# Two stacked graph-attention layers: products on unsplit float32 operands instead of three fp32r passes

## The diff under test

The eight products run on the float32 tiles themselves: `three_passes` becomes `product`, one float32 matmul for each 128-deep product. The high and low tiles go, and with them the second write of each operand: xT, v0 and p0T are now copied by ScalarE alone, g, x1T and oT by VectorE alone. q and k are still split and stacked by DMA. The weights other than Wq and Wk of layer 0 arrive transposed, so the setup no longer transposes or splits them. The order strings change: masks and exponentials go in pairs, s0 follows scores:4, xT precedes transpose:7, x1_plus follows neg:3. Heads are numbered so that scores 0 to 3 each need a different quarter of the stacks (before, scores 0, 2, 4 and 6 did).

```diff
 TENSOR_ORDER = """
 scores:2 x1T transpose:2 attend_last r
-scores:3 q
-scores:4 transpose:3 s0
+scores:3 q transpose:3
+scores:4 s0
 scores:5 k transpose:4 v0 transpose:5
 scores:6 y p0T
-scores:7 transpose:6 transpose:7 xT attend_first a0
+scores:7 transpose:6 xT transpose:7 attend_first a0
 """
 SCALAR_ORDER = """
-copy:0
-exp:0 g copy:1 x1T
+copy:0 exp:0 copy:1
 exp:1
-exp:2 q copy:2 r copy:3
-exp:3 oT p0 k copy:4 v0
-exp:4 copy:5
-exp:5 p0T xT copy:6
-exp:6 copy:7
-exp:7
+exp:2 copy:2 r q exp:3 copy:3 p0
+exp:4 k copy:4 v0
+exp:5 copy:5 p0T xT
+exp:6 copy:6 exp:7 copy:7
 """
 VECTOR_ORDER = """
 copy:0
-mask:0 stats0 rsum
-mask:1 norm0 v1 g x1T
-mask:2 rows copy:1
-mask:3 q oT copy:2 copy:3
-mask:4 p0m copy:4 k
-mask:5 copy:5 v0 copy:6
-mask:6 h1 p0T stats1
-mask:7 copy:7 xT h0
+mask:0 stats0 mask:1 rsum
+norm0 copy:1 g v1 x1T rows
+mask:2 mask:3 copy:2 oT q copy:3
+mask:4 mask:5 p0m k copy:4 copy:5
+mask:6 mask:7 h1 stats1 copy:6 copy:7 h0
 """
 GPSIMD_ORDER = """
 neg:0 rstd0
-neg:1 x1_plus rsum_wide x_plus
-neg:2
-neg:3
-neg:4 oT_lo
+neg:1 rsum_wide x_plus
+neg:2 neg:3 x1_plus
+neg:4
...
+TRANSPOSED = ("L0_gnn_Wv_w", "L1_gnn_Wq", "L1_gnn_Wk", "L1_gnn_Wv", "L1_gnn_Wo")
...
-            def three_passes(dst, lhs, rhs, lhs_cols, rhs_cols=slice(0, D)):
-
-                terms = [(lhs[a][:, k, lhs_cols], rhs[b][:, k, rhs_cols]) for k in range(C) for a, b in ((0, 0), (0, 1), (1, 0))]
-                for n, (left, right) in enumerate(terms):
-                    mm = nc.tensor.matmul(dst, left, right, start=(n == 0), stop=(n == len(terms) - 1))
+            def product(dst, lhs, rhs, lhs_cols):
+
+                for k in range(C):
+                    mm = nc.tensor.matmul(dst, lhs[:, k, lhs_cols], rhs[:, k, :], start=(k == 0), stop=(k == C - 1))
                 return mm
...
-                    if s % 2 == 0:
-                        pe.wait_ge(stacked[t.parity][s // 2], t.count_of_parity(4 * 16))
-
+                    group, r = divmod(s, PER_GROUP)
+                    if group == 0:
+                        pe.wait_ge(stacked[t.parity][r], t.count_of_parity(4 * 16))
...
 # the same in g, v0, q, s0, k, v1, y
-                    pe.wait_ge(v0_lo_done, front.count())
-                    pe.wait_ge(p0T_lo_done, front.count())
+                    pe.wait_ge(v0_done, front.count())
+                    pe.wait_ge(p0T_done, front.count())
                     if tail.started:
                         pe.wait_ge(h1_done, tail.count(C))
                     for c in range(C):
-                        mm = three_passes(a0_ps[:, c, :], (p0T_hi, p0T_lo), (v0_hi, v0_lo), slice(c * P, (c + 1) * P))
+                        mm = product(a0_ps[:, c, :], p0T_sb, v0_sb, slice(c * P, (c + 1) * P))
...
-                    nc.scalar.copy(xT_hi[:], xT_ps[:]).then_inc(xT_hi_done, 1)
+                    nc.scalar.copy(xT_sb[:], xT_ps[:]).then_inc(xT_done, 1)
...
-                    lo_biased(front, g_lo, g_ps, g_hi, g_bias, g_hi_done, g_lo_done)
+                    for a in range(C):
+                        nc.vector.tensor_scalar(g_sb[:, a, :], g_ps[:, a, :], g_bias[:, a:a + 1], None, ALU.add).then_inc(g_done, 1)
...
-                    dve.wait_ge(x1T_hi_done, mid.count())
-                    lo_part(x1T_lo[:], x1T_ps[:], x1T_hi[:]).then_inc(x1T_lo_done, 1)
+                    dve.wait_ge(x1T_full, mid.count())
+                    if t.started:
+                        dve.wait_ge(v1_full, t.count())
+                    nc.vector.tensor_copy(x1T_sb[:], x1T_ps[:]).then_inc(x1T_done, 1)
```

More of the change, by code:

```diff
@@ L96 @@
 """
-SETUP = ("m0", "biases", "wv0", "wq1", "wk1", "wv1", "wo1", "out_bias")
-SPLIT = tuple(name for name in SETUP if name not in ("biases", "out_bias"))
 TENSOR_FILL = {
     -3: "xT setup:m0 setup:biases",
-    -2: "g setup:wv0 s0 v0 setup:wq1 p0T xT a0",
-    -1: "g setup:wk1 x1T setup:wv1 setup:wo1 q s0 k v0 setup:out_bias p0T xT a0",
+    -2: "g s0 v0 p0T xT a0",
+    -1: "g x1T q s0 k v0 setup:out_bias p0T xT a0",
 }
 SCALAR_FILL = {
-    -3: "xT setup:m0",
-    -2: "g setup:wv0 p0 v0 p0T setup:wq1 xT",
-    -1: "g setup:wk1 x1T setup:wv1 q setup:wo1 p0 k v0 p0T xT",
+    -3: "setup:m0 xT",
+    -2: "p0 v0 p0T xT",
+    -1: "q p0 k v0 p0T xT",
 }
 VECTOR_FILL = {
-    -3: "xT setup:m0 setup:biases",
-    -2: "g setup:wv0 rows p0m v0 p0T setup:wq1 xT h0",
-    -1: "stats0 norm0 g setup:wk1 x1T rows setup:wv1 q setup:wo1 p0m k v0 p0T setup:out_bias xT h0",
+    -3: "setup:biases",
+    -2: "g rows p0m h0",
+    -1: "stats0 norm0 g x1T rows q p0m k setup:out_bias h0",
 }
+TRANSPOSED = ("L0_gnn_Wv_w", "L1_gnn_Wq", "L1_gnn_Wk", "L1_gnn_Wv", "L1_gnn_Wo")
 class Graph:
@@ L164, in sem @@
             return ctx.enter_context(nc.semaphore(name))
[L167 to L171, removed]
+        by_chunks = lambda w: w.rearrange("(c p) d -> p c d", p=P)
+        wq0_sb, wk0_sb = sb("wq0_sb", [C, D]), sb("wk0_sb", [C, D])
+        m0_sb = sb("m0_sb", [C, D])
+        wv0T, wq1T, wk1T, wv1T, wo1T = (sb(n, [C, D]) for n in ("wv0T", "wq1T", "wk1T", "wv1T", "wo1T"))
         ident = sb("ident", [P])
@@ L184, in build @@
         x_plus = sb("x_plus", [C, D])
[L185 to L187 removed]
+        xT_sb = sb("xT_sb", [C, N])
+        g_sb = sb("g_sb", [C, N])
+        v0_sb = sb("v0_sb", [C, D])
         row_dot = sb("row_dot", [C])
@@ L247, in build @@
         ident_zero, consts_made = sem("ident_zero"), sem("consts_made")
-        setup_ps_full, setup_hi, setup_copied = sem("setup_ps_full"), sem("setup_hi"), sem("setup_copied")
+        m0_full, biases_full, out_bias_full = (sem(n + "_full") for n in ("m0", "biases", "out_bias"))
+        m0_copied, biases_copied, out_bias_made = sem("m0_copied"), sem("biases_copied"), sem("out_bias_made")
         xT_full, g_full, v0_full, s0_full, p0T_full, a0_full = (sem(n + "_full") for n in ("xT", "g", "v0", "s0", "p0T", "a0"))
@@ L252, in build @@
         score_full, pT_full, oT_full, r_full, y_full = (sem(n + "_full") for n in ("score", "pT", "oT", "r", "y"))
[L254 to L257, removed]
+        xT_done, g_done, v0_done = (sem(n + "_done") for n in ("xT", "g", "v0"))
+        row_dot_done, row_bias_done, p0_done, p0m_done, rsum0_done, p0T_done, h0_done = (
+            sem(n + "_done") for n in ("row_dot", "row_bias", "p0", "p0m", "rsum0", "p0T", "h0"))
         x_plus_done, x1_done, x1_plus_done = sem("x_plus_done"), sem("x1_done"), sem("x1_plus_done")
-        x1T_hi_done, x1T_lo_done, q_hi_done, q_lo_done, k_hi_done, k_lo_done, v1_done = (
-            sem(n + "_done") for n in ("x1T_hi", "x1T_lo", "q_hi", "q_lo", "k_hi", "k_lo", "v1"))
+        x1T_done, q_done, k_done, v1_done = (sem(n + "_done") for n in ("x1T", "q", "k", "v1"))
+        q_hi_done, k_hi_done = sem("q_hi_done"), sem("k_hi_done")
+        f32 = lambda ap: ap.bitcast(F32)
         masked_done, neg_max_done, probs_done = sem("masked_done"), sem("neg_max_done"), sem("probs_done")
@@ L263, in build @@
         rsum_wide_done = sem("rsum_wide_done")
-        rsum_done, r_done, oT_done, oT_hi_done, oT_lo_done, h1_done = (
-            sem(n + "_done") for n in ("rsum", "r", "oT", "oT_hi", "oT_lo", "h1"))
+        rsum_done, r_done, oT_done, h1_done = (sem(n + "_done") for n in ("rsum", "r", "oT", "h1"))
         stats_done, mean_var_done, var_eps_done, rstd_done = (
@@ L285, in build, with once @@
         block = ctx.enter_context(nc.Block())
-        setup_ps = {"m0": work[0], "biases": work[2], "wv0": score_ps[0], "wq1": score_ps[1], "wk1": pT_ps[0], "wv1": pT_ps[1],
-                    "wo1": oT_ps, "out_bias": score_ps[0]}
+        m0_ps, biases_ps, out_bias_ps = work[0], work[2], score_ps[0]
         def order_of(t, steady, fill={}):
             return (fill.get(t.offset, steady) if t.peeled else steady).split()
-        def wait_setup(eng, g, name):
+        def once(eng, g, semaphore, value):
             if g.peeled and g.offset == 0:
-                eng.wait_ge(setup_copied, SETUP.index(name) + 1)
+                eng.wait_ge(semaphore, value)
         FIRST_LOOPED, PAIRS = 1, (B - 4) // 2
@@ L335, in load_layer1 @@
             def load_layer1():
[L336 to L339, removed]
+                for tile, w in ((wq1T, wq1), (wk1T, wk1), (wv1T, wv1), (wo1T, wo1)):
+                    sp.dma_start(tile[:], by_chunks(w)).then_inc(layer1_landed, 16)
                 with nc.allow_non_contiguous_dma(reason="a few hundred bias values, once"):
-                    sp.dma_start(bv1_col[:], bv1.rearrange("(c p) -> p c", p=P)).then_inc(layer1_landed, 16)
+                    for tile, b in ((bv1_col, bv1), (bq1_col, bq1), (bk1_col, bk1)):
+                        sp.dma_start(tile[:], b.rearrange("(c p) -> p c", p=P)).then_inc(layer1_landed, 16)
                     sp.dma_start(bo1_row[:], bo1.rearrange("(a d) -> a d", a=1).to_broadcast([P, D])).then_inc(layer1_landed, 16)
-                    for tile, b in ((bq1_col, bq1), (bk1_col, bk1)):
-                        for r in range(PER_GROUP):
```

(161 more changed lines are left out.)

54 lines of the change are left out of this document (24 added, 30 removed).

## The computation

```python
def L0(x, adj):                       # one head
    q, k, v = x @ Wq.T + bq, x @ Wk.T + bk, x @ Wv.T + bv
    w = adj * exp(q @ k.T)
    return (w / w.sum(2, keepdims=True)) @ v

def L1(x, adj):                       # 8 heads of 32
    q, k, v = (x @ W.T + b split into heads)
    s = (q @ k.T) * 32 ** -0.5 * (adj + adj)
    ctx = softmax(s) @ v              # heads joined again
    return ctx @ Wo.T + bo

x = layernorm(x + L0(x, adj))
x = layernorm(x + L1(x, adj))
```

## Where the time went without the edit

| What | Value |
|---|---|
| median of 3 runs | 752.31 us |
| profiled execution, its span | 753.6 us |
| PE (TensorE matmul) busy | 703.3 us, 93%, 6192 instructions |
| DVE (VectorE) busy | 645.7 us, 86% |
| ACT (ScalarE) busy | 563.9 us, 75% |
| POOL (GpSimd) busy | 318.5 us, 42% |
| chain that ended last | PE 42%, DVE 17%, ACT 13%, issue 13%, POOL 11% |
| largest part of that chain | PE work L491 (the three passes), 20% |
| mean granted TensorE clock | 0.989 |

### One profiled run, no edit

The page is one execution under the profiler, slowest core; times in us unless marked ns, Lnnn a source line. Parts: engine busy times, 40 slices in busy tenths (PEclk is TensorE's granted clock), DMA queues, the critical chain, the costliest instruction groups (busy, mean ns, idle before and its releaser), DMA issues.

```text
span 753.6 us, 22516 instructions
## 1 busy us (share of the span) xinstructions
PE 703.3 (93%) x6192; PEld 635.2 (84%) x6192; DVE 645.7 (86%) x2289; ACT 563.9 (75%) x1677; POOL 318.5 (42%) x711
## 2 busy tenths in 40 slices
PE   6789999999999999999999999999999999999783
PEld 6778898888889988888898888889888888988661
DVE  1788989999998999999899999989999999999761
ACT  2457888777778887777878777788878778788672
POOL 1123533454454345545434454543445454344433
PEclk9999999999999999999999999999999999999997
DMA  5166555546665454666555456655545665554440
GB/s 167 43 155 155 130 136 142 138 130 162 167 156 127 129 138 130 155 167 163 129 126 138 130 149 167 167 127 132 138 130 141 167 167 131 133 139 100 122 117 29
DMA packets 79445, 103.06 MB, mean 137 GB/s; under 512 B 11840, under 2 KB 46656, under 8 KB 79424
## 3 DMA queue, kind: packets, MB, share of 16 engines
q1 hardware_dynamic: 78608, 102.28, 53.7%
q10 hardware_dynamic: 816, 0.53, 0.2%
HBM read 27.27 MB, written 8.39 MB: 47 GB/s over the span
## 4 chain that ended last, share of the span: by engine, by line
PE 42%; DVE 17%; ACT 13%; issue 13%; POOL 11%; DMA 1%; SPq 1%; POOLq 1%; DVEq 1%; ACTq 0%
PE work L491 20%; PE pT_ps L500 7%; ACT probs L725 5%; POOL rstd L411 5%; PE oT_ps L570 4%; DVE masked L853 4%; DVE x L974 4%; PE work L500 4%; PE score_ps L587 3%; POOL out L423 3%; PE work L646 3%; ACT pT L732 2%; ACT parts L769 1%; ACT p L779 1%; DVE p0T_lo L834 1%
## 5 line engine op out<-in xcount | busy, mean ns | idle before, releaser
L725 ACT ACTIVATE probs<-masked,neg_max 128x256 f32<-128x256 f32 x512 | 257.2, 509 | 81.8 <-POOL neg_max L431 61.6
L431 POOL TENSOR_SCALAR neg_max<-row_max 128x2 f32<-128x2 f32 x256 | 56.1, 219 | 369.5 <-DVE row_max L853 362.2
L853 DVE CUSTOM_DVE_ANT_0 masked<-score_ps,adj_heads 128x256 f32<-128x256 f32 x512 | 195.2, 419 | 10.1 <-PE score_ps L587 6.1
L500 PE MATMUL pT_ps<-ident,probs 128*128 128x128 f32 x1024 | 149.6, 273 | 1.8 <-ACT probs L725 1.0
L500 PEld LDWEIGHTS pT_ps<-ident,probs 128*128 128x128 f32 x1024 | 116.8, 140 | 4.9 <-issue 1.2
L587 PE MATMUL score_ps<-stacks 128*128 128x256 f32 x512 | 113.6, 304 | 2.8 <-DMA stacks<-parts 2.7
L732 ACT COPY pT<-pT_ps 128x512 f32<-128x512 f32 x192 | 114.2, 595 | 2.6 <-PE pT_ps L500 2.5
L725 ACT ACTIVATION_READ_ACCUMULATOR probs<-masked,neg_max 128x1 f32 x512 | 100.0, 195 | 0.0
L587 PEld LDWEIGHTS score_ps<-stacks 128*128 128x128 f32 x512 | 78.4, 191 | 3.7 <-DMA stacks<-parts 2.5
L500 PE MATMUL work<-ident,x 128*128 128x128 f32 x256 | 47.6, 289 | 27.4 <-DVE x L974 22.0
L570 PE MATMUL oT_ps<-pT,v 128*32 128x256 f32 x1024 | 69.2, 388 | 0.7 <-ACT pT L732 0.7
(11 more groups left out here) (130 smaller groups left out, 2215.1 us busy)
## 6 DMA issues: line engine op xcount, KB each, us to landing
stacks<-parts SPq DMA_DIRECT2D x512, 128.0 KB, 2.3
x<-in_x SPq DMA_DIRECT2D x32, 256.0 KB, 2.8
adj_front<-in_adj SPq DMA_DIRECT2D x32, 256.0 KB, 3.0
adj_heads<-in_adj SPq DMA_DIRECT2D x32, 256.0 KB, 3.4
out_x<-out SPq DMA_DIRECT2D x32, 256.0 KB, 2.3
wk_sb<-in_L_gnn_Wk_w ACTq DMA_DIRECT2D x1, 256.0 KB, 4.0
wq_sb<-in_L_gnn_Wq_w SPq DMA_DIRECT2D x1, 256.0 KB, 4.3
wv_sb<-in_L_gnn_Wv_w ACTq DMA_DIRECT2D x1, 256.0 KB, 5.1
```

What stands on the lines that cost most here:

```text
L431: nc.gpsimd.tensor_scalar(neg_max[:, h, :], row_max[:, h, :], -SCALE, 0.0, ALU.mult, ALU.add).then_inc(neg_max_done, 1)
L500: mm = nc.tensor.transpose(dst[:, a, c * P:(c + 1) * P], src[:, c, a * P:(a + 1) * P], ident[:])
L725: nc.scalar.activation(probs[h % RING][:, c, :], masked[h % RING][:, c, :], ACT.Exp, bias=neg_max[:, h, c:c + 1], scale=SCALE, accum_out=r ...
L853: nc.vector.tensor_tensor_reduce(masked[h % RING][:, c, :], score_ps[h % 2][:, c, :], adj_heads[g.parity][:, c, :], 1.0, LOWEST, ALU.mult, ...
```

## Measured

The kernel now needs 5.9% more time.

The changed kernel takes 797.37 us (median of 4 runs, 795.34 to 798.32) against 752.41 us for the kernel before (median of 4): ratio 1.0591, 95% interval 1.0547 to 1.0636, 45 us slower. It lies under the forecast range of 806 to 845 us.

A forecast was written before the change was run, and what follows sets the result against it. TensorE was taken to bound the steady state: 3.0 to 4.3 us more work an entry, net +1.9 to +3.0 after removed waits, times 31 about +59 to +93 us, less about 3 for setup. Forecast 824 us, range 806 to 845.

The forecast's parts named there:

- TensorE as the bound, slower as the outcome: Whole kernel: TensorE bounds the steady state and the change makes it slower, chance 0.97 (same 0.01, faster 0.02).
- The price of the product: TensorE's products in each entry: unsplit costs about four passes instead of three, 0.45 to 0.50 us against 0.36, +3.0 to 4.3 us.
- The upper end, 0.25 us an instruction: Unsplit instruction at full clock: at most 0.25 us, from four side by side in the attend stage taking 1.00 us.
- the lower end of 0.225: Unsplit instruction at full clock: estimated at no less than 0.225 us, or 0.45 us a product.
- The removed waits: TensorE's hand-overs: the wait for x1, about 0.7 us an entry, mostly goes, and some tenths more from other bubbles and merged order.
- the 3 us for the setup: Setup: weight transposes and splits leave it, taking about 3 us off the whole time.

## Review

### Why the prediction was wrong

**Main cause, shown.** The kernel is 45 us slower because TensorE bounds it and an unsplit float32 product takes 0.43 us where three fp32r passes take 0.36 us: 2.4 us more in each of the 32 entries, of which 0.9 came back in removed waits. With the kernel before left as it was but for unsplit products, the time went from 752.7 to 814.8 us, +62 us. With the changed kernel taken back to three fp32r passes (their operands rounded, no low parts) it went from 797.4 to 743.7 us, so the sign of the whole result hangs on the product form. All the rest of the change together, single copies, merged order and shorter setup, saved 17.4 us beside unsplit products and 9 us beside three passes.

**TensorE as the bound, slower as the outcome: right.** Between 100 and 700 us TensorE's matmuls are busy for 600.00 us of 600 in the changed kernel. An entry grew from 21.87 to 23.37 us, 1.50 us. The entries are worth 42 us of the 42.9 us between the two spans; up to the first reciprocal transposes (those of rsum_wide) the changed kernel lost 1.9 us (72.1 to 74.0 us), and behind the last full entry it won 1.4 us.

**The price of the product: the step that failed.** The prediction said that an unsplit product is about four fp32r passes instead of three, 0.45 to 0.50 us against 0.36, and so 3.0 to 4.3 us more TensorE work an entry (32 times its own difference is 2.9 to 4.5). It took 0.43 us: a stage of four products 1.72 us instead of 1.42, 2.4 us over eight stages. The entries say the same without the stages. The shorter entries before took 21.51 us, of which 0.57 us were a wait, so an entry of three passes without waits takes 20.94 us; with four fp32r passes and no wait recorded it took 24.74 us, which less 32 passes of 0.119 us is 20.93. 23.37 - 20.94 is 2.43 us. Two errors lay in the price. The rows for the first, from the timeline of the kernel before: two unsplit instructions of the setup, with the start of what follows them, and two fp32r passes where the granted clock reads 0.50.

```profile
8.26 1.06 PE L512 MATMUL work<-wk_sb,wq_sb 128*128 128x256 f32 x2
9.12 0.43 PE L519 MATMUL work<-bq_col,wk_sb 128*128 128x1 f32 x2
...
33.15 0.41 PE L491 MATMUL work<-x1T_lo,wq_hi 128*128 128x256 f32 x1
33.36 0.41 PE L491 MATMUL work<-x1T_hi,wq_lo 128*128 128x256 f32 x1
```

- It was read in a slow stretch of the setup and carried to full speed. The prediction's 0.45 us is a mean of eight that takes in the first instruction, 0.59 us; each of the others takes 0.43 us there (9.12 - 8.26, for two) and 0.215 us at full speed, half. An fp32r pass takes 0.214 us there (ten in 2.14 us from 13.60 us on) and 0.119 us at full speed, not 0.107. So the unsplit product is four passes in the slow stretch and 3.6 at full speed. The instruction's own price halved, 0.215 us, gives the measured 0.43 us a product; four fp32r passes at full speed do not. The profile's granted clock reads 1.00 from 5.5 to 16 us, so its rows do not show what slowed that stretch; but from 31.1 to 34.3 us it reads 0.50, the lower level, and an fp32r pass takes the same 0.21 us (33.15 to 33.36). The Trainium skill, FP8 and Floating Point Precision, section TensorE Precision Notes, says that true FP32 is four passes through the array. In the slow stretch the trace agrees with it as a price in fp32r passes. At full speed it does not, 0.43 us against 0.48: four fp32r passes for each product gave 838.1 us, 41 us over the changed kernel.
- The upper end, 0.25 us an instruction, came from dividing the 1.00 us of the attend stage by four. That was only a bound, and the products' instructions took 0.215 us, under even the lower end of 0.225.

**The removed waits: right in kind, somewhat too large.** The forecast took 1.1 to 1.3 us an entry off for shorter hand-overs, and 0.93 us came off (21.87 - 20.94), all of it waits for the x1 that VectorE writes: 0.57 us in every entry at the transposes of x, the rest in every second entry at the score pair ahead of them. Unsplit products in the old order already hid part of it (an entry took 23.86 us there); the lighter engines and the merged order gave the remaining 0.49 us. With the product priced rightly and this credit kept, the sum would have been 784 to 790 us, under the 797 measured. In the forecast of 824 us the price was about 38 us too high; the credit, about 8 us too large, and the 3 us for the setup went the other way. What is left is the 27 us between 824 and 797.

**The setup: the 3 us were not seen by themselves.** The first reciprocal transposes came 1.9 us later in all. With the old order and unsplit products they came at 75.4 us, with the new order and three passes at 68.0 us, so setup, copies and order together saved 1.4 us beside unsplit products and 4.1 us beside three passes; the longer products of the first steps outweighed it. What the dropped transposes and splits saved of this alone is open.

**Left open.** The 0.49 us an entry, most of the 17.4 us, are waits of TensorE: with unsplit products in the old order it waited for x1 in one entry and for pT from ScalarE in the next, and in the changed kernel for neither. Whether the lighter VectorE and ScalarE or the merged order ended them was not separated. Why an fp32r pass does not halve from the slow stretch to full speed no run shows.

### What to carry to other kernels

Price an instruction form at the speed at which it will run, and leave the first instruction of a row out of the mean: a ratio read in a slow stretch need not hold at full speed (here an unsplit instruction got 2.0 times as fast, an fp32r pass 1.8 times). Where one engine is the bound, work taken from the others is worth at most that engine's waits. Measure these by the distance between starts against the same instructions without a wait: the recorded idle time was 0.6 us an entry here, the waits were worth 0.93. Three fp32r passes by hand paid for their extra copies: going unsplit cost 62 us and gave back 17.

### What was not expected of the hardware

- An fp32r 128x128 by 256 pass takes 0.119 us in a row of its kind, an unsplit float32 instruction of the same shape 0.215 us, and a product needs two of these: 0.43 us, between three and four passes. In the slow stretch it was four (0.43 us an instruction, 0.214 us a pass).
- Where fp32r and unsplit instructions meet, recorded starts shift between neighbours. An fp32r stage behind unsplit transposes shows 1.52 us instead of 1.42, and the transposes 0.35 instead of 0.44. An unsplit product ahead of two score passes shows 1.54 us instead of 1.72, and the scores 0.43 instead of 0.24. The sums agree within 0.01 us.
- With three passes in the new order, the DMA issues and transfers of the stacks came to 37% of the chain. TensorE's recorded idle for them was only 7.0 us in 600, some 0.26 us an entry, while its waits for everything cost 0.6 us an entry by the starts, most of it where it waits for the stacks.
